# Moving the second sequence's mixer attention from the head into the steps of the first sparse run

## The chip, the cores and the metric

The kernel runs on the 8 cores of one Trainium2 chip. The batch of 16 sequences is cut in eight: each core computes two sequences, called A and B here (n = 0 and 1 in the code), with all weights, and no core talks to another. The time is that of the slowest core, in microseconds (us) of the device. A core has five engines that each run their own list of instructions in order: TensorE (PE, matmul and transpose), VectorE (DVE), ScalarE (ACT, activations and copies), GpSimd (POOL) and SyncE (SP, which issues the DMAs). They wait for each other by semaphores.

## The reference

Each sequence has 256 tokens of 128 channels. Six blocks follow each other, each on the layer norm of x:

```
x = x + 0.5 * ffn(ln(x))       # one 128x128 matmul, with a folded low-rank part
x = x + mixer(ln(x))           # L0_attn
x = x + 0.5 * ffn(ln(x))
x = x + 0.5 * sparse(ln(x))    # L1_ffn
x = x + gla(ln(x))             # gated linear attention, a recurrence
x = x + 0.5 * sparse(ln(x))
```

The mixer is a recurrence and then an attention of 16 heads of 8 channels over its result:

```
M = g_t * M + k_t v_t;  h_t = q_t M          # sequential over t
Q, K = _l2norm(h Wq + bq), _l2norm(h Wk + bk);  V = x Wv + bv
attn = softmax(Q K * softplus(temp));  out = (attn V) Wo + bo
```

The sparse block is an attention of 8 heads of 64 channels with a causal mask, in which every token and head takes one of 8 value experts and one of 8 output experts, by the largest gate:

```
gates = sigmoid(x w_gate);  gm = one_hot(argmax(gates)) * gates
values = einsum(gm, value_experts, x);  attn = softmax(causal(q k))
out = einsum(gm, output_experts, attn values).sum(heads)
```

## The kernel before

All weights and activations stay in SBUF. The five engines' programs are written out step by step. A stage (ffn, mixer front, mixer end, sparse front, gla) is a generator for each engine that yields a number ahead of each of its steps; `Beside` runs the steps of one or more stages whose numbers are reached when another, main stage calls `until(point)`. The numbers are tables at the head of the file (`B_FRONT_AT`, `A_END_AT`, `FFN_AT` and so on), one tuple for each engine. So the order on each engine is fixed by hand, and an instruction whose semaphore is late holds all that is behind it on its engine.

The order of the program is: the first ffn of both sequences; the mixer's front for A as main stage with B's front as side (15 steps, `FRONT_STEPS`, lines 1524 to 1533); A's attention with the rest of B's front beside it; B's attention with A's mixer end, A's second ffn and A's sparse front beside it; then four sparse runs, `MOE_RUNS` (r = 0 and 2 for A, 1 and 3 for B), each with a side stage: B's mixer end and ffn beside run 0, the gla of A beside run 1 and of B beside run 2, nothing beside run 3. Towards the end of a run the sparse front of the next one stands between its steps (`following`).

The mixer's front, for each sequence: projections, eight value channels in four chunks (PE L435, DVE products L450 and scans L459), the state times q (L468 on POOL for the first half and on DVE for the second), its sum on PE (L478), projected rows (PE L569, DVE L697), squares and their sums (ACT L636, DVE L704, L705), an inverse root (ACT L196, L197, DVE L202 to L204), scaling (L710, L711), high and low parts of q and k (DVE L719 to L722, ACT L644), then turned (PE transposes L583, copies ACT L649 and DVE L726). The attention (`attention_tensor`, `attention_scalar`) goes by pairs of heads: scores of two heads (PE L756), one exponential for each head (ACT L805), and two pairs later a weighing of four heads (PE L774), whose result ScalarE copies (L796). The mixer's end turns it back (PE L822), divides (DVE L850, L853), projects out (PE L835) and adds to x (DVE L859).

A sparse run: for each of four pairs of heads the masked score rows (PE L1041 to L1047), the row maximum (DVE L1223) and the exponential (ACT L1159), with one expert value of three matmuls (PE L1062 to L1064, selected by DVE L1217) behind each head; then eight turned probabilities (PE L1081, ACT L1168), each with another expert value; a weighing (PE L1093); and sixteen steps of spreading (PE L1110), picking (DVE L1247) and output matmuls (PE L1119); last the sum into x (DVE L1252). The sparse front makes the norm, 24 projection matmuls for q and k (PE L921 to L923) and the gate logits (PE L949), from which VectorE makes the one-hot choice (L1001 to L1012) that the selections need.

On GpSimd stand the power of the norms (L170), the split of weights into a high and a low part (L311 and L315; ScalarE makes the high parts, L298 and L303), and the spreading pattern (L288). SyncE loads nine packs of weights at the start and stores x at the end; its list is the same before and after.

## Time and profile before

| what | value |
|---|---|
| time, median of 2 runs | 323.75 us (323.01 to 324.5) |
| time of the profiled execution | 323.59 us |
| its span, slowest core (7) | 321.8 us, mean granted clock 0.878 |
| PE busy | 266.5 us, 83% of the span |
| DVE busy | 208.8 us, 65% |
| ACT busy | 126.5 us, 39% |
| POOL busy | 63.9 us, 20% |
| chain that ended last | PE 57%, DVE 28%, ACT 6%, issue 5% |
| DMA | 7.87 MB, all but the output in the first 30 us |

The span runs from a core's first to its last instruction. "Busy" is the time in which an engine had an instruction in work; where PE is at 1.2 GHz the same matmuls are busy for longer. The chain is followed back from the last instruction, so its shares say which engine's work lay on the path that set the end. The clock is the share of 2.4 GHz that TensorE was granted, 0.5 being 1.2 GHz.

### The profile page before, as it was taken

Reading aid. Unit: us, or ns where it says so; the run is one execution under the profiler, and the core shown is the slowest. Engines: PE = TensorE matmul, PEld = TensorE weight load, DVE = VectorE, ACT = ScalarE, POOL = GpSimd, SP = SyncE. Lnnn points to the kernel's source line nnn. Section 1 sums busy time; section 2 is a strip of 40 time slices with the busy share of each in tenths; the row PEclk is TensorE's granted clock in tenths of the full one; section 3 lists DMA queues with packets and bytes.
Section 4 is the critical chain, followed back from the end, with each engine's and each line's share of the span. In section 5 each row is a group of like instructions: output and inputs, shape, how many; then the busy total and the mean of one; then the engine's idle time right before and its main releaser. Section 6 shows DMA issues by size and latency. Waiting matters only on the chain.

```text
span 321.8 us, 4849 instructions; the slowest of 8 cores (315.4 to 321.8 us)
## 1 busy us (share of the span) xinstructions
PE 266.5 (83%) x1846; PEld 204.9 (64%) x1846; DVE 208.8 (65%) x456; ACT 126.5 (39%) x360; POOL 63.9 (20%) x75
## 2 busy tenths in 40 slices
PE   1677501757989989999999879899997989999996
PEld 0455301523444766889976758797675879868896
DVE  3649898455132089656585988648599764786563
ACT  2154310526666636710336833132684313267100
POOL 3302085660001001101000452200035310001000
...
DMA packets 2247, 7.87 MB, mean 24 GB/s; under 512 B 176, under 2 KB 1328, under 8 KB 1968
## 3 DMA queue, kind: packets, MB, share of 16 engines
...
q8 instruction: 14, 0.23, 0.3%
...
## 4 chain that ended last, share of the span: by engine, by line
PE 57%; DVE 28%; ACT 6%; issue 5%; DMA 2%; POOL 1%; SPq 0%; DVEq 0%; ACTq 0%
PE bank L1119 16%; DVE all_M L459 6%; DVE mixer_vaug L1217 5%; PE bank L1110 4%; PE bank L774 4%; PE bank L1062 3%; PE bank L1093 3%; PE bank L583 2%; DVE moe_minus_max L1223 2%; PE bank L756 2%; PE bank L1064 2%; PE bank L1063 2%; PE bank L1081 2%; PE bank L921 2%; DMA all_pack_ffn<-in_ffn 2%
## 5 line engine op out<-in xcount | busy, mean ns | idle before, releaser
L1217 DVE COPY_PREDICATED mixer_vaug<-moe_onehot,bank 128x512 f32<-128x512 uint32 x64 | 45.0, 724 | 9.3 <-PE bank L1064 9.2
L1119 PE MATMUL bank<-all_pack_moe_o,all_turned_place 128*128 128x128 f32 x352 | 46.4, 275 | 0.0
L1119 PEld LDWEIGHTS bank<-all_pack_moe_o,all_turned_place 128*128 128x128 f32 x352 | 43.0, 191 | 0.0
L1159 ACT ACTIVATE mixer_probs<-bank,moe_minus_max 128x128 f32<-128x128 f32 x64 | 26.0, 415 | 35.5 <-DVE moe_minus_max L1223 35.5
L1247 DVE TENSOR_TENSOR all_turned_place<-bank,mixer_probs 128x512 f32<-128x512 f32 x44 | 29.7, 685 | 13.0 <-PE bank L1110 8.3
L1062 PE MATMUL bank<-all_experts_high,moe_n_high 128*128 128x512 f32 x64 | 30.3, 474 | 3.9 <-DVE mixer_vaug L1217 3.9
L1110 PE MATMUL bank<-moe_picksT,moe_spread 128*128 128x256 f32 x128 | 29.8, 318 | 0.5
L170 POOL TENSOR_TENSOR all_rstd<-all_var_eps,all_minus_half 128x2 f32<-128x2 f32 x12 | 8.4, 699 | 106.2 <-DVE all_var_eps L165 106.1
L1168 ACT ACTIVATE all_turned_place<-bank,moe_top_gate 128x256 f32<-128x256 f32 x64 | 23.4, 420 | 9.9 <-PE bank L1081 9.8
L459 DVE TENSOR_TENSOR_SCAN all_M<-all_decay,all_kv 128x256 f32<-128x256 f32 x32 | 26.1, 855 | 0.0
L1063 PE MATMUL bank<-all_low_moe_v,moe_n_high 128*128 128x512 f32 x64 | 25.2, 394 | 0.0
L805 ACT ACTIVATE mixer_probs<-bank,all_exp_shift 128x512 f32<-128x512 f32 x32 | 20.8, 687 | 11.2 <-PE bank L756 11.2
L1064 PE MATMUL bank<-all_experts_high,moe_n_low 128*128 128x512 f32 x64 | 25.1, 392 | 0.0
L1247 DVE TENSOR_TENSOR moe_picked<-bank,mixer_probs 128x512 f32<-128x512 f32 x20 | 13.8, 688 | 13.2 <-PE bank L1110 13.1
L1110 PEld LDWEIGHTS bank<-moe_picksT,moe_spread 128*128 128x128 f32 x128 | 19.5, 191 | 3.5 <-DVE all_turned_place L1247 1.9
L1119 PE MATMUL bank<-all_pack_moe_o,moe_picked 128*128 128x128 f32 x160 | 21.1, 275 | 0.0
L583 PE MATMUL bank<-all_pack_ffn,mixer_parts 128*128 128x128 f32 x32 | 7.9, 427 | 15.8 <-DVE mixer_parts L722 14.7
L468 POOL TENSOR_TENSOR all_prod<-all_M,all_qT 128x1024 f32<-128x1024 f32 x6 | 14.2, 2374 | 30.5 <-DVE all_M L459 30.5
L1223 DVE TENSOR_REDUCE moe_minus_max<-bank 128x1 f32<-128x128 f32 x64 | 18.4, 350 | 2.7 <-PE bank L1047 2.6
L1119 PEld LDWEIGHTS bank<-all_pack_moe_o,moe_picked 128*128 128x128 f32 x160 | 19.5, 191 | 0.0
L1062 PEld LDWEIGHTS bank<-all_experts_high,moe_n_high 128*128 128x128 f32 x64 | 12.0, 188 | 11.5 <-DVE mixer_vaug L1217 7.7
L583 PEld LDWEIGHTS bank<-all_pack_ffn,mixer_parts 128*128 128x128 f32 x32 | 6.3, 224 | 17.6 <-DVE mixer_parts L722 15.8
(205 smaller groups left out, 510.5 us busy)
## 6 DMA issues: line engine op xcount, KB each, us to landing
...
```

Source lines behind the costliest of these rows:

```text
L459: dve.tensor_tensor_scan(s.M[:, e, :], s.decay[:, n, :], s.kv[:, e, :], 0.0, ALU.mult, ALU.add).then_inc(s.scan_done, 1)
L805: act.activation(s.probs[:, at % (2 * LANES), :], k.bank[SCORE_BANKS[at % 3]][:, :], ACT.Exp, bias=k.exp_shift[:, h:h + 1]).then_inc(s.exp ...
L1062: pe.matmul(out, high, k.experts_high[:, e, :], start=True, stop=False)
L1063: pe.matmul(out, high, k.experts_low[:, e, :], start=False, stop=False)
L1064: pe.matmul(out, low, k.experts_high[:, e, :], start=False, stop=True).then_inc(s.experts_ready, 1)
L1110: ins = pe.matmul(s_banks[g % 2][:, j * T:(j + 1) * T], s.spread[:, p, e + j, :], s.picksT[:], start=True, stop=True)
L1119: ins = pe.matmul(acc[:, t * C:(t + 1) * C], s.picked[g % 3][:, j, t * P:(t + 1) * P], w["moe_o"][:, p, e + j, :], start=(g == 0 and j == ...
L1159: ins = act.activation(s.probs[:, h, at], s_banks[h % 3][:, at], ACT.Exp, bias=s.minus_max[:, h, t:t + 1], accum_out=s.sums[:, t * EH + h: ...
L1168: ins = act.activation(s.probsT[:, h, at], s_banks[h % 2][:, at], ACT.Copy, scale=s.top_gate[:, t * EH + h:t * EH + h + 1])
L1217: dve.copy_predicated(s.values[:, t, :, :], s.onehot[:, t, :, e:e + 1].bitcast(U32).broadcast_to([P, EH, EK]), e_banks[j % 2][:, :].rearra ...
L1223: ins = dve.tensor_reduce(s.minus_max[:, h, t:t + 1], s_banks[h % 3][:, t * P:t * T + P], AX_X, ALU.max, negate=True)
L1247: dve.tensor_tensor(s.picked[g % 3], s_banks[g % 2][:, :].rearrange("p (j t) -> p j t", t=T), s.oT[:, g // (NE // 2), :].unsqueeze(1).broa ...
```

## The change

B's attention is no longer the main stage of a part of its own. A's whole path (front, attention, end, ffn, sparse front) is now one list of steps 0 to 44, `first`, and B's (front, attention, end, ffn) another, `second`, which goes on as the side stage of run 0 with its numbers from 100. Three of B's eight score pairs, six of its sixteen exponentials and its first weighing stay in the head, before run 0's first step; the other five score pairs, ten exponentials and seven weighings stand in run 0, at its steps 1 to 14. B's end and ffn follow them, at steps 15 to 21 instead of 0 to 10. B's turns (steps 38 and 39) stand beside A's end. B's scores go through two PSUM banks where there were three, its sums through one where there were two, and its probabilities lie in the place of the recurrence's states; it has its own turned q and k and its own values.

On GpSimd the splits of the q and k weights wait for A's parts and B's first product stands behind them; the expert splits follow, and the spreading pattern comes after A's ffn and sparse front. In every sparse front the gate logits stand ahead of the projections.

```diff
-B_FRONT_AT = {"tensor": (2, 4, 6, 7, 9, 10, 10, 13, 15, 17, 19, 24, 27), "scalar": (3, 4, 4, 4, 4, 17, 18, 19, 21, 25),
-              "vector": (1, 2, 5, 8, 9, 10, 13, 14, 15, 15, 15, 16, 16, 16, 18)}
+TURN, RUN = 36, 100
+B_FRONT_AT = {"tensor": (2, 4, 6, 9, 10, 10, 12, 23, 22, 24, 26, 38, 39), "scalar": (3, 4, 4, 4, 4, 24, 26, 28, 32, 39),
+              "vector": (1, 2, 7, 8, 12) + (14,) * 8 + (39, 40)}
...
+B_ATTENTION_AT = {"tensor": (40, 40, 42, 42, 43, 44, 101, 102, 103, 104, 105, 106, 107, 108, 109, 110, 111, 112, 113, 114),
+                  "scalar": (41, 41, 43, 43, 44, 44, 102, 103, 104, 105, 106, 107, 108, 109, 110, 111, 114)}
+END_AT = {"tensor": (115, 116, 117), "scalar": (116,), "vector": (115, 117)}
+FFN_AT = {"tensor": (119, 121), "scalar": (119,), "pool": (117, 118), "vector": (117, 118, 121)}
...
-SCORE_BANKS, SUM_BANKS = (5, 6, 7), (0, 1)
+SCORE_BANKS, SUM_BANKS = ((5, 6, 7), (5, 6)), ((0, 1), (7,))
...
-    for n in range(B):
-        query_states(pool, s, n, 0)
+    query_states(pool, s, 0, 0)
+    pool.wait_ge(s.parts_ready, 1)
+    split_whole(pool, k)
+    query_states(pool, s, 1, 0)
...
-        if of(n, heads[1], H) >= 3:
-            pe.wait_ge(s.exp_done, of(n, heads[1], H) - 2)
+        if n and pair == 0:
+            pe.wait_ge(s.exp_done, of(n, 0, H))
+        elif heads[1] >= len(banks):
+            pe.wait_ge(s.exp_done, of(n, heads[1] + 1 - len(banks), H))
...
-            if g == 0 and n:
-                pe.wait_ge(s.on_ready, n)
-            elif g >= 2:
-                pe.wait_ge(s.oT_ready, of(n, g - 1, GROUPS))
+            if g >= len(sums):
+                pe.wait_ge(s.oT_ready, of(n, g + 1 - len(sums), GROUPS))
...
     for pair in range(H // 2 + lag):
+        yield at[2 * pair]
         if pair < H // 2:
             scores(pair)
-        beside.until(first + 2 * pair)
+        yield at[2 * pair + 1]
         if pair >= lag:
             weigh((pair - lag) // TILES, (pair - lag) % TILES)
...
-    pe.wait_ge(s.low_ready, r + 1)
-    for b in (1, 0):
-        project(b, k.bank[Q_BANKS[b]], k.query_parts, s.q_psum)
-    yield at[2]
...
+    pe.wait_ge(s.nT_ready, r + 1)
     for t in range(TILES):
         ins = pe.matmul(k.bank[LOGIT_BANKS[later]][:, t * EH * NE:(t + 1) * EH * NE], s.nT[:, n, t * P:(t + 1) * P],
                         k.w["moe_gate"], start=True, stop=True)
     ins.then_inc(s.logits_psum, 1)
+    yield at[2]
+    pe.wait_ge(s.low_ready, r + 1)
+    if r == 0:
+        pe.wait_ge(k.whole_split, 2)
+    for b in (1, 0):
+        project(b, k.bank[Q_BANKS[b]], k.query_parts, s.q_psum)
...
             mixer_front_pool(pool, k, mixer)
-            split_pool(pool, k)
+            split_experts(pool, k)
+            Beside(ffn_pool(pool, k, ffn, 2), moe_front_pool(pool, k, moe, 0, (0, 0))).until(END)
             spread_pool(pool, k, moe)
-            Beside(ffn_pool(pool, k, ffn, 2), moe_front_pool(pool, k, moe, 0, (0, 0))).until(END)
```

Three places show the order as it was and is. The first is VectorE in the head, from A's projected rows on (`mixer_qk`; `mixer_ss` and `mixer_rs` are the inverse root's small tiles, `all_kv` and `all_M`, later `all_states`, are chunks of B). Before:

```order
L697 TENSOR_TENSOR mixer_qk<-bank,all_pack_mix_back 128x2x2x128
L450 SCALAR_TENSOR_TENSOR all_kv<-bank,all_pack_mix_front,all_kT 128x256 x2
L459 SCALAR_TENSOR_TENSOR all_M<-all_decay,all_kv 128x256 x2
L704 TENSOR_REDUCE mixer_ss<-mixer_qk_sq 128x64
L705 TENSOR_SCALAR mixer_ss<-mixer_ss 128x64
L450 SCALAR_TENSOR_TENSOR all_kv<-bank,all_pack_mix_front,all_kT 128x256 x2
L459 SCALAR_TENSOR_TENSOR all_M<-all_decay,all_kv 128x256 x2
L202 TENSOR_TENSOR mixer_rs<-mixer_guess,mixer_ss 128x64
L203 SCALAR_TENSOR_TENSOR mixer_rs<-mixer_rs,mixer_guess 128x64
L204 SCALAR_TENSOR_TENSOR mixer_rs<-mixer_rs,mixer_guess 128x64
L710 TENSOR_TENSOR mixer_rs<-mixer_rs,all_l_scale 128x64
L711 TENSOR_TENSOR mixer_qk<-mixer_qk,mixer_rs 128x512
```

After:

```order
L714 TENSOR_TENSOR mixer_qk<-bank,all_pack_mix_back 128x2x2x128
L721 TENSOR_REDUCE mixer_ss<-mixer_qk_sq 128x64
L722 TENSOR_SCALAR mixer_ss<-mixer_ss 128x64
L205 TENSOR_TENSOR mixer_rs<-mixer_guess,mixer_ss 128x64
L206 SCALAR_TENSOR_TENSOR mixer_rs<-mixer_rs,mixer_guess 128x64
L207 SCALAR_TENSOR_TENSOR mixer_rs<-mixer_rs,mixer_guess 128x64
L727 TENSOR_TENSOR mixer_rs<-mixer_rs,all_l_scale 128x64
L728 TENSOR_TENSOR mixer_qk<-mixer_qk,mixer_rs 128x512
L736 CAST mixer_parts<-mixer_qk 128x64x8
L737 TENSOR_TENSOR mixer_parts<-mixer_qk,mixer_parts 128x64x8
L739 TENSOR_TENSOR mixer_parts<-mixer_qk,mixer_parts 128x32x16
L462 SCALAR_TENSOR_TENSOR all_states<-bank,all_pack_mix_front,all_kT 128x256 x2
```

B's two chunks that stood behind the rows and the sums have moved behind A's parts (`mixer_parts`).

The second is GpSimd in the head (`all_prod` is the state times q, `all_low_moe_front` and `all_low_moe_v` are the low parts of the weights). Before:

```order
L468 TENSOR_TENSOR all_prod<-all_M,all_qT 128x1024 x2
L664 TENSOR_TENSOR all_x<-all_x,all_pack_mix_back 128x256 x2
L311 TENSOR_TENSOR all_low_moe_front<-all_pack_moe_front,all_query_high 128x512
L311 TENSOR_TENSOR all_low_moe_front<-all_pack_moe_front,all_key_high 128x512
L315 TENSOR_TENSOR all_low_moe_v<-all_pack_moe_v,all_experts_high 128x512 x8
L288 CAST moe_spread<-all_pack_moe_masks 128x1024 x4
L170 TENSOR_TENSOR all_rstd<-all_var_eps,all_minus_half 128x2
```

After:

```order
L480 TENSOR_TENSOR all_prod<-all_states,all_qT 128x1024
L315 TENSOR_TENSOR all_low_moe_front<-all_pack_moe_front,all_query_high 128x512
L315 TENSOR_TENSOR all_low_moe_front<-all_pack_moe_front,all_key_high 128x512
L480 TENSOR_TENSOR all_prod<-all_states,all_qT 128x1024
L681 TENSOR_TENSOR all_x<-all_x,all_pack_mix_back 128x256 x2
L323 TENSOR_TENSOR all_low_moe_v<-all_pack_moe_v,all_experts_high 128x512 x8
L173 TENSOR_TENSOR all_rstd<-all_var_eps,all_minus_half 128x2
L368 TENSOR_TENSOR all_x<-all_x,all_b_ffn 128x256
L173 TENSOR_TENSOR all_rstd<-all_var_eps,all_minus_half 128x2
L1001 TENSOR_TENSOR moe_n_low<-all_nT,moe_n_high 128x256
L292 CAST moe_spread<-all_pack_moe_masks 128x1024 x4
```

The splits of q and k weights stand between the two products, and the spreading pattern (`moe_spread`) stands behind A's `moe_n_low`.

The third is run 0 on TensorE and ScalarE, at its second pair of heads (`mixer_second_turned` and `all_states` are B's turned q and k and B's probabilities after the change). TensorE before:

```order
L1044 MATMUL bank<-mixer_parts 128x128 x2
L1047 MATMUL bank<-mixer_parts 128x256 x2
L1062 MATMUL bank<-all_experts_high,moe_n_high 128x512
L1063 MATMUL bank<-all_low_moe_v,moe_n_high 128x512
L1064 MATMUL bank<-all_experts_high,moe_n_low 128x512
L830 MATMUL bank<-all_pack_ffn,mixer_on 128x128 x2
L1062 MATMUL bank<-all_experts_high,moe_n_high 128x512
L1063 MATMUL bank<-all_low_moe_v,moe_n_high 128x512
L1064 MATMUL bank<-all_experts_high,moe_n_low 128x512
L835 MATMUL bank<-all_pack_mix_back,mixer_onT 128x128 x2
```

TensorE after:

```order
L1061 MATMUL bank<-moe_kT,moe_qT 128x128 x2
L1064 MATMUL bank<-moe_kT,moe_qT 128x256 x2
L1079 MATMUL bank<-all_experts_high,moe_n_high 128x512
L1080 MATMUL bank<-all_low_moe_v,moe_n_high 128x512
L1081 MATMUL bank<-all_experts_high,moe_n_low 128x512
L773 MATMUL bank<-mixer_second_turned 128x256 x4
L1079 MATMUL bank<-all_experts_high,moe_n_high 128x512
L1080 MATMUL bank<-all_low_moe_v,moe_n_high 128x512
L1081 MATMUL bank<-all_experts_high,moe_n_low 128x512
L789 MATMUL bank<-all_states,mixer_second_vaug 32x256 x4
```

ScalarE before, run 0's first heads:

```order
L1159 ACTIVATE mixer_probs,moe_sums<-bank,moe_minus_max 128x128
L1159 ACTIVATE mixer_probs,moe_sums<-bank,moe_minus_max 128x256
L1159 ACTIVATE mixer_probs,moe_sums<-bank,moe_minus_max 128x128
L1159 ACTIVATE mixer_probs,moe_sums<-bank,moe_minus_max 128x256
L842 ACTIVATE mixer_onT<-bank 128x256
L1159 ACTIVATE mixer_probs,moe_sums<-bank,moe_minus_max 128x128
L1159 ACTIVATE mixer_probs,moe_sums<-bank,moe_minus_max 128x256
```

ScalarE after, from its second head on:

```order
L1176 ACTIVATE mixer_probs,moe_sums<-bank,moe_minus_max 128x128
L1176 ACTIVATE mixer_probs,moe_sums<-bank,moe_minus_max 128x256
L823 ACTIVATE all_states<-bank,all_exp_shift 128x512
L1176 ACTIVATE mixer_probs,moe_sums<-bank,moe_minus_max 128x128
L1176 ACTIVATE mixer_probs,moe_sums<-bank,moe_minus_max 128x256
L823 ACTIVATE all_states<-bank,all_exp_shift 128x512
L813 ACTIVATE mixer_oT<-bank 128x256
L1176 ACTIVATE mixer_probs,moe_sums<-bank,moe_minus_max 128x128
L1176 ACTIVATE mixer_probs,moe_sums<-bank,moe_minus_max 128x256
L823 ACTIVATE all_states<-bank,all_exp_shift 128x512
```

Behind each expert value of three matmuls there now stands a score pair or a weighing of B's attention, and behind each head's two row exponentials one of B's (L823), with a copy of B's sums (L813) now and then.

## Rows read from the trace of the kernel before

**Rows 1.** Spans of the cores, and their mean granted TensorE clock.

```profile
core 3: 315.4 us, clock 0.919
...
core 7: 321.8 us, clock 0.878
```

**Rows 2.** Stretches: busy us (x instructions) by engine; clock, DMA share, GB/s.

```profile
88.00:94.00 6.00, 4.33 (x40) 2.89 (x42) 1.26 (x6) 3.74 (x8) 0.00 (x0) 1.00 0.00 0
94.00:106.00 12.00, 12.00 (x80) 5.28 (x78) 3.75 (x16) 7.86 (x15) 2.74 (x4) 0.51 0.01 1
111.00:114.00 3.00, 3.00 (x32) 2.21 (x32) 0.40 (x2) 1.93 (x6) 0.00 (x0) 0.95 0.00 0
```

**Rows 3.** Timeline (start, us, instruction) of DVE, sequence A's chain.

```profile
30.50 0.69 DVE L427 TENSOR_TENSOR all_v_parts<-bank,all_v_parts 64x512 fp32r<-64x512 f32 x1
...
38.37 0.69 DVE L697 TENSOR_TENSOR mixer_qk<-bank,all_pack_mix_back 128x512 f32<-128x512 f32 x1 [1.53 <-PE bank L569]
...
46.94 1.21 DVE L202 TENSOR_TENSOR mixer_rs<-mixer_guess,mixer_ss 128x64 f32<-128x64 f32 x1
...
54.61 0.69 DVE L722 TENSOR_TENSOR mixer_parts<-mixer_qk,mixer_parts 128x512 fp32r<-128x512 f32 x1
```

**Rows 4.** The same of DVE, sequence B's twin of that chain.

```profile
71.88 0.69 DVE L697 TENSOR_TENSOR mixer_qk<-bank,all_pack_mix_back 128x512 f32<-128x512 f32 x1 [3.66 <-PE bank L569]
...
74.79 0.23 DVE L202 TENSOR_TENSOR mixer_rs<-mixer_guess,mixer_ss 128x64 f32<-128x64 f32 x1 [0.61 <-ACT mixer_guess L197]
...
77.62 0.68 DVE L722 TENSOR_TENSOR mixer_parts<-mixer_qk,mixer_parts 128x512 fp32r<-128x512 f32 x1
```

**Rows 5.** The same of POOL, the weight splits and the spread.

```profile
44.83 1.64 POOL L311 TENSOR_TENSOR all_low_moe_front<-all_pack_moe_front,all_query_high 128x512 fp32r<-128x512 f32 x1
...
48.04 4.92 POOL L315 TENSOR_TENSOR all_low_moe_v<-all_pack_moe_v,all_experts_high 128x512 fp32r<-128x512 f32 x4
...
64.33 5.44 POOL L288 CAST moe_spread<-all_pack_moe_masks 128x1024 fp32r<-128x1024 bf16 x4
```

**Rows 6.** The same of PE, A's turns, attention, end and projections.

```profile
58.49 1.97 PE L583 MATMUL bank<-all_pack_ffn,mixer_parts 128*128 128x128 f32 x8 [1.18 <-ACT mixer_turned L649]
...
61.93 0.80 PE L756 MATMUL bank<-mixer_turned 32*128 32x256 f32 x4 [0.62 <-DVE mixer_turned L726]
...
68.03 1.08 PE L478 MATMUL bank<-all_prod,all_pack_mix_back 128*32 128x256 f32 x8 [3.57 <-DVE all_prod L468]
...
89.98 1.10 PE L822 MATMUL bank<-all_pack_ffn,mixer_oT 128*128 128x128 f32 x8
...
106.28 0.58 PE L921 MATMUL bank<-moe_n_high,all_query_high 128*128 128x256 f32 x1
...
111.35 0.28 PE L923 MATMUL bank<-moe_n_low,all_key_high 128*128 128x256 f32 x1
```

**Rows 7.** The same of DVE, run 0's first row maximum and last sum.

```profile
116.43 1.15 DVE L1223 TENSOR_REDUCE moe_minus_max<-bank 128x1 f32<-128x128 f32 x4
...
162.92 0.42 DVE L1252 SCALAR_TENSOR_TENSOR all_x<-bank,all_x 128x256 f32<-128x256 f32 x1 [0.84 <-PE bank L1119]
```

**Rows 8.** The same of PE in run 0, first turned probabilities, weighing.

```profile
127.54 0.55 PE L1081 MATMUL bank<-all_pack_ffn,mixer_probs 128*128 128x128 f32 x3
...
137.64 2.82 PE L1093 MATMUL bank<-all_turned_place,mixer_vaug 128*64 128x256 f32 x32 [0.18 <-DVE mixer_vaug L1217]
```

**Rows 9.** All engines, run 3, which has nothing beside it.

```profile
281.50 1.15 DVE L1223 TENSOR_REDUCE moe_minus_max<-bank 128x1 f32<-128x128 f32 x4 [0.40 <-PE bank L1047]
...
282.16 0.37 ACT L1159 ACTIVATE mixer_probs<-bank,moe_minus_max 128x128 f32<-128x128 f32 x1 [1.08 <-DVE moe_minus_max L1223]
...
284.30 1.15 DVE L1223 TENSOR_REDUCE moe_minus_max<-bank 128x1 f32<-128x128 f32 x4 [0.40 <-PE bank L1047]
```

**Rows 10.** PE, a weighing of two groups; ACT, two exponentials of attention.

```profile
88.42 1.07 PE L774 MATMUL bank<-mixer_probs,mixer_vaug 128*32 128x256 f32 x16 [0.64 <-ACT mixer_probs L805]
...
90.00 1.27 ACT L805 ACTIVATE mixer_probs<-bank,all_exp_shift 128x512 f32<-128x512 f32 x2
```

210 lines of the change are left out of this document (102 added, 108 removed).

## The prediction

> **What bounds the kernel now.** I read the spans of the cores first, then the granted clock by stretch, then the timelines of each engine. The slowest core ends at 321.8 us at a mean clock of 0.878, the quickest at 315.4 us at 0.919, with the same instructions [rows 1]: what differs is how long TensorE is at 1.2 instead of 2.4 GHz in the head. On the slowest core the granted clock is 0.51 from 94 to 106 us, although TensorE is then busy all the time; a short piece, 88 to 94 us, is at 1.00, and from 111 us it is back up (0.95) [rows 2]. The 24 projections between start 0.22 us apart (106.28 to 111.35 us) [rows 6], which is the low clock again. The slowest core counts, so I work on it.
>
> The program is a head (up to the first row maximum of sparse run 0 at 116.43 us), run 0 from there to its sum into x at 162.92 us [rows 7], so 46.5 us, and three more runs that the change barely touches. In the head sequence A's chain decides: projected rows on VectorE at 38.37, parts done at 55.3 [rows 3], scores from 61.93, heads turned back at 89.98, expert projections from 106.28 us [rows 6]. Run 0 is bound by TensorE, with a loop TensorE, VectorE, ScalarE, TensorE behind its scores [rows 9].
>
> **The change, part by part, against this execution's 323.59 us** (span 321.8 us, 1.8 us around it; the median of the runs is 323.75). Each step says when A gets there.
>
> 1. *Weight splits behind A's parts.* From 44.83 us GpSimd runs ten splits (two of 1.64 us, eight of 1.23 us) [rows 5], and VectorE's smallest operations beside them take 1.21 us where B's twins, with GpSimd idle, take 0.23 us [rows 3, 4]. Four such steps, two of B's chunks of products and scans and the wide multiply lie between A's projected rows and its parts: 16.9 us from 38.37 to 55.3. B's same chain, 71.88 to 78.30 us, needs 6.4 us [rows 4]. After the change, A's chain has neither B's chunks nor a split beside it. It also starts 0.9 us earlier, as A's last chunk goes ahead of B's value split (0.69 us) [rows 3] and its softplus sum. Parts at 44.0 us, **11.3 us earlier**. Scores follow 6.6 us after the parts as now, at 50.6.
>
> The row shows the price (1.21 against 0.23 us). The Trainium skill, SBUF — State Buffer, "Who interferes with whom", says that a VectorE instruction with two SBUF inputs contends with a GpSimd instruction that reads SBUF, the loser blocked for a whole instruction. By it the stall is moved, not removed: the splits would now hold B's scans, and the spread copies the gates. The trace agrees with the page on the small operations.
>
> 2. *What the splits now stand beside.* After A's parts, B's remaining three chunks run under GpSimd's splits and first product. I take a pair of contended chunks at 3.4 us instead of 2.1, which ends B's second product at about 60.4 us, 9.8 us into A's scores. TensorE in its new order comes to the sum that needs it after 9.4 us of its own work, so this costs 0.8 us; nothing if the scans are free, about 5 if every one waits twice. Behind that wait on TensorE stand A's scores, so it would be paid in full. The spread copies (four in 5.44 us) [rows 5] now start after the low part of A's norm, beside the gate chain; that chain may lose 3 us, but the key projections and the first rows cover it, since the logits come first.
>
> 3. *A's attention.* Now 61.93 to 89.98, 28.05 us [rows 6]. B's two turns (1.97 us each [rows 6]) leave it, the 3.57 us wait for B's product [rows 6] is replaced by the 0.8 above, and B's value rows (four matmuls; half of a turn's eight, 1.0 us) enter: 22.3 us. The head groups are turned back at 73.0 us.
>
> 4. *A's end to its projections.* Now 16.3 us. B's turns stand here now, the second one waits for ScalarE's copy of the first and is queued in front of A's dense matmul: 3.0 us. The turning back was at 2.4 GHz (1.10 us [rows 6]) and is at 1.2 if the clock has not risen: 0.9. Logits and a B score pair go ahead of the projections, 2.0 us, and B's steps that stood in front of A's give back 2.2. Sum 20.0 us: query projections from 93.0.
>
> 5. *Projections to the first row maximum.* Now 10.15 us. The 24 projections keep their 5.1 us, but B's score pair 2 between them waits for two exponentials that ScalarE does behind the query copies: 1.9 us; it takes 0.8, a group of weighing 1.1, rows at the low clock 2.2. Against that, the gates no longer come last. 11.2 us: first maximum at 104.2, **12.2 us earlier than now**.
>
> 6. *Clock in the head.* Between the scores' middle and their end TensorE gets B's value rows, both sums and the projected rows without a gap, a stretch like the one after which the clock rose at 87 us on this core. I count on one such piece at the high clock, a few us around the turn back: −2.5. None would be 0; high throughout, as on core 3, whose whole span is 6.4 us shorter [rows 1], −6.4.
>
> 7. *Run 0, scores.* A row pair without anything beside takes 2.80 us (281.50 to 284.30) [rows 9]. Added per pair are a B score pair, four matmuls of 256 columns at 0.107 us (half of 0.213, the projections' spacing), 0.43 us, and a B weighing group, 0.54 us (sixteen matmuls in 1.07) [rows 10]. But B's scores have two banks, so pair k waits for both exponentials of pair k−1, and ScalarE does the second of these behind the row exponentials of this run's third head. That chain: rows end to ScalarE 0.7, two row exponentials 0.8, one B exponential 0.6 [rows 9, 10], 2.25 us in all, while TensorE has one expert value, 0.7 us, to do: **1.5 us of waiting in each of three pairs**. So 3.75 + 5.3 + 5.3 + 4.1 = 18.5 us up to the first turned probabilities, where now it takes 11.2 (116.35 to 127.54) [rows 7, 8]. +7.3. Queued behind the wait are expert values and the next rows, and VectorE and ScalarE wait for those.
>
> 8. *Run 0, turns.* Now 10.1 us (127.54 to 137.64) [rows 8]. The last score pair (0.43, again with a wait of 0.8), three weighing groups (1.6) and the turning back (1.0) enter, the ffn steps (0.6) leave: 13.15. +3.05.
>
> 9. *Run 0, outputs.* B's end and its ffn come here. VectorE now waits for the out projection before it makes the first picked tile, then does the add and statistics: TensorE's third spread comes 2.7 us later; the norm's wait for GpSimd 0.4, matmuls 0.6. +3.7.
>
> 10. *The rest.* TensorE starts run 0 at 1.2 GHz or nearly: +1.0 (0 to 3). Logits ahead of projections at the three run boundaries fill a short wait for the low part: −0.4. Own buffers, banks and semaphores: nothing, no instruction's size changes.
>
> Sum: −12.2 − 2.5 + 7.3 + 3.05 + 3.7 + 1.0 − 0.4 = −0.05; 323.59 − 0.05 gives **323.5 us**. The head gets shorter by some 15 us and run 0 longer by about 14.
>
> **Rivals.**
> *The run absorbs attention (chance 0.25).* If the waits of steps 7 to 9 are hidden, because B's exponentials get ahead on ScalarE, run 0 costs only TensorE's own time: five score pairs at 0.43 and seven groups at 0.54, 5.9 us, in place of 14. Then 323.5 − 8.1 = 315.4. For it: the end steps and ffn cost run 0 little now; VectorE and ScalarE have room (ACT 39% of the span). Against it: a plain run is already bound by the same loop, with a gap of only 0.4 us on VectorE [rows 9].
>
> *The clock falls for good (chance 0.13).* From about 73 to 93 us TensorE has short steps with VectorE and ScalarE between; after such a piece the clock went from 1.00 to 0.51 at 94 us and stayed there through 17 us of busy work, to 111 us [rows 2, 6]. The change thins just this part and puts a wait between the two halves of the projections. If run 0 begins at 1.2 GHz and stays there, its expert values and rows, 14 us of work up to the turns, double. Price: half a us for each us it stays low; slower than 330.2 us if it is low for over 13 us of run 0. Then about 331. Against it: on this core it rose within 5 us of the projections' start.
> The Trainium skill, TensorE: Matmul & The Clock Gate, "HAM oscillation — how this bites in real kernels", says that a TensorE whose bursts are parted by long waits drops its clock and pays the warm-up each time. By that rule this rival would be the outcome; the trace agrees that it falls after the thin piece, not that it stays.
>
> *The head does not shorten as said (chance 0.1).* If B's chain under the splits is late by 5 us (step 2), it delays A's attention and then the reciprocal queued behind B's parts on VectorE: 328.5.
>
> **How the numbers follow.** The forecast, head and run cancelling within 319 to 328 us, has 0.52. Two per cent, about what a measurement of this kernel can tell from no change, is 6.5 us: under 317.3 counts as faster, over 330.2 as slower. The absorbing rival is mostly faster (0.22 of 0.25), the forecast holds 0.02 of faster by a clock that stays high; slower is the clock rival and a little of the late head. Faster 0.24, same 0.62, slower 0.14. The range for 8 in 10 goes from 315.4, the absorbing rival, to 329.5, short of the clock rival: 315.5 to 329.5; the forecast's own is 319 to 328.
>
> **What would show it.** Right: VectorE's L205 to L727 at 0.22 us each and L739 ending near 44; first L773 near 50.6; L839 near 73; first L1240 near 104; in run 0 rows of TensorE's L773 with a wait for ScalarE's L823 of about 1.5 us, three times; first L1098 18 us after the first maximum; first L1269 about 60 us after it. Wrong: a run 0 under 54 us (the waits are hidden), scores of A later than 53 us (the splits hold it), or a clock of 0.5 beyond the first rows of run 0.

## The result and the profile after

The changed kernel takes 326.1 us in the median of 20 runs, where the kernel before, run beside it, takes 323.82 us in the median of 19: the ratio is 1.0073, with a 95% interval of 1.0049 to 1.0097. That is a little slower than before, beyond what the interval leaves to noise. It is inside the range of the prediction and 2.6 us above its figure, but the forecast was no change. One of the 20 runs took 1304.8 us, with two of its cores four times slower than the rest, and the ratios leave out such slow runs. A ratio is formed from the single runs, so it is not quite that of the two medians.

The trace shown is of another execution of the same kernel (e1 below), since the one profiled first is the one of 1304.8 us. Its slowest core is core 1. The view of the spans, to be read beside [rows 1]:

```profile
core 1: 323.9 us, clock 0.884
core 2: 318.1 us, clock 0.925
```

Core 7 took 321.8 us before; core 1 takes 323.9 now. The same busy time by stretch and granted clock as [rows 2], for core 1:

```profile
66.00:70.00 4.00, 2.49 (x32) 0.95 (x28) 3.09 (x9) 2.79 (x7) 0.00 (x0) 0.92 0.00 0
70.00:84.00 14.00, 9.10 (x36) 7.20 (x36) 4.93 (x16) 2.65 (x6) 1.42 (x2) 0.50 0.00 1
84.00:94.00 10.00, 6.23 (x26) 4.89 (x26) 6.05 (x17) 3.36 (x8) 5.42 (x6) 0.54 0.00 1
98.00:102.00 4.00, 4.00 (x28) 2.32 (x21) 1.40 (x5) 2.13 (x7) 0.00 (x0) 0.74 0.02 4
100.60:113.60 13.00, 10.33 (x74) 5.58 (x78) 6.90 (x18) 8.33 (x30) 0.00 (x0) 1.00 0.00 0
102.00:114.00 12.00, 9.33 (x71) 4.72 (x70) 5.90 (x14) 7.58 (x28) 0.00 (x0) 0.99 0.00 0
114.00:118.00 4.00, 3.64 (x19) 2.11 (x15) 1.73 (x6) 0.97 (x5) 0.00 (x0) 0.60 0.00 0
142.00:146.00 4.00, 4.00 (x27) 4.00 (x27) 0.69 (x1) 0.38 (x1) 0.00 (x0) 0.69 0.01 4
```

From 70 to 94 us TensorE is at 0.50 to 0.54, with work in 65% and 62% of the time. The clock rises among the projections, is low once more up to 100.1 us, and is back at 1.00 when run 0 begins at 100.60 us. Inside run 0 it falls again: 0.60 from 114 to 118 us, 0.69 from 142 to 146. Before, nothing in run 0 was low.

The timeline of VectorE in the head, sequence A's chain, which answers [rows 3], and one pair of B's scans under a split:

```profile
36.32 0.67 DVE L714 TENSOR_TENSOR mixer_qk<-bank,all_pack_mix_back 128x512 f32<-128x512 f32 x1
...
39.21 0.22 DVE L205 TENSOR_TENSOR mixer_rs<-mixer_guess,mixer_ss 128x64 f32<-128x64 f32 x1 [0.61 <-ACT mixer_guess L200]
...
42.04 0.68 DVE L739 TENSOR_TENSOR mixer_parts<-mixer_qk,mixer_parts 128x512 fp32r<-128x512 f32 x1
...
50.29 3.27 DVE L471 TENSOR_TENSOR_SCAN all_states<-all_decay,all_states 128x256 f32<-128x256 f32 x2
```

L205 (L202 before) takes 0.22 us, not 1.21. The parts are done at 42.72 us (55.3 before), and the stretched scans stand behind them. The timeline of TensorE, which answers [rows 6] and [rows 8]: first scores, turning back, the key turn in front of A's feed-forward matmul, query projections, run 0's score pairs of B, first turned probabilities, weighing, and two of the spreads:

```profile
49.37 0.79 PE L773 MATMUL bank<-mixer_first_turned 32*128 32x256 f32 x4 [1.04 <-DVE mixer_first_turned L743]
...
70.47 1.97 PE L839 MATMUL bank<-all_pack_ffn,mixer_oT 128*128 128x128 f32 x8 [0.48 <-ACT mixer_oT L813]
...
80.88 1.97 PE L598 MATMUL bank<-all_pack_ffn,mixer_parts 128*128 128x128 f32 x8 [1.45 <-ACT mixer_second_turned L664]
...
82.64 1.06 PE L349 MATMUL bank<-all_w_ffn,all_nT 128*128 128x128 f32 x4
...
90.37 0.58 PE L936 MATMUL bank<-moe_n_high,all_query_high 128*128 128x256 f32 x1
...
106.69 0.50 PE L773 MATMUL bank<-mixer_second_turned 32*128 32x256 f32 x4 [1.33 <-ACT all_states L823]
...
112.08 0.50 PE L773 MATMUL bank<-mixer_second_turned 32*128 32x256 f32 x4 [1.35 <-ACT all_states L823]
...
118.57 0.50 PE L773 MATMUL bank<-mixer_second_turned 32*128 32x256 f32 x4 [0.93 <-ACT all_states L823]
...
120.46 0.55 PE L1098 MATMUL bank<-all_pack_ffn,mixer_probs 128*128 128x128 f32 x3
...
134.32 2.82 PE L1110 MATMUL bank<-all_turned_place,mixer_vaug 128*64 128x256 f32 x32
...
139.90 0.50 PE L1127 MATMUL bank<-moe_picksT,moe_spread 128*128 128x256 f32 x2 [2.12 <-DVE all_turned_place L1264]
...
148.22 0.51 PE L1127 MATMUL bank<-moe_picksT,moe_spread 128*128 128x256 f32 x2 [1.11 <-DVE all_turned_place L1264]
```

And the first row maximum and the last sum of run 0 on VectorE, which answer [rows 7]:

```profile
100.60 1.15 DVE L1240 TENSOR_REDUCE moe_minus_max<-bank 128x1 f32<-128x128 f32 x4 [6.58 <-PE bank L1064]
...
165.69 0.42 DVE L1269 SCALAR_TENSOR_TENSOR all_x<-bank,all_x 128x256 f32<-128x256 f32 x1 [0.85 <-PE bank L1136]
```

So the head ends at 100.60 instead of 116.43 us, 15.8 us earlier, and run 0 takes 65.1 instead of 46.5 us, 18.6 more. Run 0 divides into the scores (up to the first turned probabilities), the turns (up to the weighing) and the outputs:

| us | before | predicted | core 1 now | quickest core now (2) |
|---|---|---|---|---|
| head, to the first row maximum | 116.43 | 101.7 (104.2, and the clock's −2.5) | 100.60 | 97.43 |
| scores | 11.1 | 18.5, and 1.0 low clock | 19.86 | 18.77 |
| turns | 10.1 | 13.15 | 13.86 | 13.86 |
| outputs | 25.3 | 29.0 | 31.37 | 29.89 |

### The profile page after: what moved, and what is told of

Read it like the earlier page. It is cut to its first block, busy times and chain, and to the rows that moved or that the text cites. A ratio compares the mean times of both kernels' runs of the same rounds, so it can differ in the third digit from the quotient of the medians.

```text
span 1303.0 us, 4850 instructions; the slowest of 8 cores (320.8 to 1303.0 us)
## 1 busy us (share of the span) xinstructions
PE 1274.0 (98%) x1846; PEld 950.6 (73%) x1846; DVE 204.6 (16%) x456; ACT 128.3 (10%) x360; POOL 62.4 (5%) x76
## 4 chain that ended last, share of the span: by engine, by line
PE 97%; DVE 1%; ACT 1%; DMA 0%; issue 0%; POOL 0%; SPq 0%; DVEq 0%; ACTq 0%
PE bank L1136 26%; PE bank L1079 7%; PE bank L1127 7%; PE bank L1081 6%; PE bank L1080 6%; PE bank L1098 5%; PE bank L1110 5%; PE bank L789 3%; PE bank L1064 3%; PE bank L1061 2%; PE bank L773 2%; PE bank L936 2%; PE bank L422 2%; PE bank L938 2%; PE bank L598 2%; PE bank L490 2%
## 5 line engine op out<-in xcount | busy, mean ns | idle before, releaser
L1136 PE MATMUL bank<-all_pack_moe_o,all_turned_place 128*128 128x128 f32 x352 | 248.7, 1043 | 0.0
L1136 PEld LDWEIGHTS bank<-all_pack_moe_o,all_turned_place 128*128 128x128 f32 x352 | 245.7, 955 | 0.0
L1127 PE MATMUL bank<-moe_picksT,moe_spread 128*128 128x256 f32 x128 | 127.2, 1195 | 3.2 <-DVE all_turned_place L1264 3.2
L1079 PE MATMUL bank<-all_experts_high,moe_n_high 128*128 128x512 f32 x64 | 129.7, 2026 | 0.0
L1136 PE MATMUL bank<-all_pack_moe_o,moe_picked 128*128 128x128 f32 x160 | 113.1, 1045 | 0.0
L1136 PEld LDWEIGHTS bank<-all_pack_moe_o,moe_picked 128*128 128x128 f32 x160 | 111.8, 952 | 0.0
L1127 PEld LDWEIGHTS bank<-moe_picksT,moe_spread 128*128 128x128 f32 x128 | 100.9, 937 | 14.8 <-issue 10.1
L1081 PE MATMUL bank<-all_experts_high,moe_n_low 128*128 128x512 f32 x64 | 107.0, 1671 | 0.0
L1080 PE MATMUL bank<-all_low_moe_v,moe_n_high 128*128 128x512 f32 x64 | 106.6, 1666 | 0.0
L1098 PE MATMUL bank<-all_pack_ffn,mixer_probs 128*128 128x128 f32 x96 | 74.0, 1046 | 0.0
## 6 DMA issues: line engine op xcount, KB each, us to landing
all_pack_moe_o<-in_moe_o SPq DMA_DIRECT2D x1, 2048.0 KB, 21.2
```

The lines of the kernel that those rows point to most:

```text
L1079: pe.matmul(out, high, k.experts_high[:, e, :], start=True, stop=False)
L1080: pe.matmul(out, high, k.experts_low[:, e, :], start=False, stop=False)
L1081: pe.matmul(out, low, k.experts_high[:, e, :], start=False, stop=True).then_inc(s.experts_ready, 1)
L1098: ins = pe.transpose(s_banks[h % 2][:, b * P:(b + 1) * P], s.probs[:, h, b * P:(b + 1) * P], w["ident"])
L1127: ins = pe.matmul(s_banks[g % 2][:, j * T:(j + 1) * T], s.spread[:, p, e + j, :], s.picksT[:], start=True, stop=True)
L1136: ins = pe.matmul(acc[:, t * C:(t + 1) * C], s.picked[g % 3][:, j, t * P:(t + 1) * P], w["moe_o"][:, p, e + j, :], start=(g == 0 and j == ...
```

## The experiments

All times are medians beside runs of the kernel before (323.5 to 324.0 us in these comparisons); a ratio is to the runs of that kernel, with its 95% interval. "Score phase" is the stretch from the first row maximum to the first turned probabilities.

**e1: the changed kernel again** (no edit).

> The changed kernel once more, unedited, for an undisturbed trace. Theory (the waits of the second sequence's score pairs in run 0, with the clock falling between them, and a longer output phase, cost what the head gained): first row maximum near 99 us, run 0 about 65 us from there to its sum into x, three waits of 1.3 to 1.4 us of TensorE's L773 for ScalarE's L823, time near 326 us. Rival (the extra time of run 0 belongs to that one execution): run 0 near 60 us and the time near 323.5 us.

326.23 us, ratio 1.0114 (1.0049 to 1.0179). The waits are there: 1.33, 1.35 and 0.93 us on core 1 in the rows above, and 1.33 to 1.35 us three times on the cores whose clock held. The eight cores differ in a telling way. Three of them need 18.75 to 18.77 us for the score phase, near the forecast's 18.5; the other five need 19.7 to 21.2 us, with the same instructions and the clock low in one or two pieces of it. The execution profiled first agrees: of the six cores that were not four times slower one needs 18.8 us and five need 20.6 to 21.2. Outputs take 29.9 us on five cores and 31.2 to 31.4 on three; on core 1 the clock was low behind the third spread's wait.

**e2: B's exponentials one place earlier on ScalarE.**

```diff
-                  "scalar": (41, 41, 43, 43, 44, 44, 102, 103, 104, 105, 106, 107, 108, 109, 110, 111, 114)}
+                  "scalar": (41, 41, 43, 43, 44, 44, 101, 102, 103, 104, 105, 106, 107, 108, 109, 110, 114)}
```

> One row of the table of step places: the second sequence's exponentials 6 to 15 each one place earlier on ScalarE, so that the second exponential of a pair stands behind the row exponential of head 1, 3, 5 instead of 2, 4, 6. Theory (the 1.3 to 1.4 us waits of L773 for L823 come from that place, and they thin TensorE so that the clock falls): the three waits go, 4 us, and the low clock inside run 0 with them, up to 4 more: 318 to 322 us, faster than both kernels. Rival 1 (ScalarE's row exponentials now wait behind B's and hold VectorE and the rows in return): waits move to TensorE's row matmuls and the time stays within 1.5 us of 326. Rival 2 (the clock falls because of the head, not of these waits): only the 4 us, 322 us, with the granted clock still low in the score phase.

319.42 us, ratio 0.9873 (0.9832 to 0.9915). Not one row of L773 in run 0 has a wait left. Stretches of its slowest core, 7, and its first turned probabilities:

```profile
102.00:114.00 12.00, 12.00 (x98) 6.52 (x90) 7.66 (x19) 9.33 (x35) 0.00 (x0) 1.00 0.00 1
114.00:118.00 4.00, 4.00 (x36) 2.45 (x29) 2.09 (x4) 3.77 (x11) 1.35 (x4) 1.00 0.00 0
...
114.20 0.55 PE L1098 MATMUL bank<-all_pack_ffn,mixer_probs 128*128 128x128 f32 x3
```

TensorE is busy throughout at a clock of 1.00, the score phase is 14.5 us on every core (14.53 to 14.56) and the turns 13.05. That is 4.2 us less than the 18.75 with waits and an even clock, and 5.3 less than core 1's 19.86: the waits of step 7 are real, and where they stand the clock adds to them. The head and the outputs are as they were (first row maximum at 98.2 to 100.5 us, outputs 29.9 us on five cores and 31.2 on three). Nothing came back on the rows (rival 1).

**e7: the waits kept, but filled.**

```diff
+        if n and pair >= 4:
+            pe.wait_ge(s.exp_done, of(n, heads[0] + 1 - len(banks), H))
+            for _ in range(6 if pair < 7 else 3):
+                pe.matmul(k.bank[banks[0]][:, 0:P], k.w["ident"], k.w["ident"], start=True, stop=True)
```

> The changed kernel with its waits left in place but filled: before the second sequence's score pairs 4, 5 and 6 TensorE makes six, before pair 7 three matmuls of 128 columns whose results are overwritten by the scores, work added that computes nothing. Theory (the clock falls inside run 0 because TensorE stands still in these waits): the granted clock stays at 1.00 from 102 us on every core, first row maximum to first turned probabilities is 18.7 to 19 us on every core instead of 18.75 to 21.2, and the time falls to 324 to 325 us although work is added. Rival (the clock falls for what the head did, whatever fills the waits): the spread between cores stays at 18.8 to 21.2 us, and the time at 326 or above.

323.79 us, ratio 0.9999 (0.9978 to 1.0019). Stretches of core 1:

```profile
102.00:114.00 12.00, 11.99 (x92) 8.09 (x91) 5.82 (x16) 6.17 (x22) 0.00 (x0) 1.00 0.00 0
114.00:118.00 4.00, 4.00 (x33) 2.83 (x32) 1.75 (x4) 3.13 (x12) 0.00 (x0) 1.00 0.02 6
```

The score phase is 18.72 to 18.79 us on all eight cores. Twenty-one matmuls of no use make the kernel 2.4 us faster, because each core then keeps 2.4 GHz where five of eight had lost it. So the low clock in the score phase comes from TensorE's standing still there and not from the head, and it costs up to 2.4 us on top of the waits' own 4.2. The outputs, which were not filled, still take 31.2 us on four cores and 29.9 on the others.

**e3: VectorE's addition to x behind the first picked tile.**

```diff
-END_AT = {"tensor": (115, 116, 117), "scalar": (116,), "vector": (115, 117)}
-FFN_AT = {"tensor": (119, 121), "scalar": (119,), "pool": (117, 118), "vector": (117, 118, 121)}
+END_AT = {"tensor": (115, 116, 117), "scalar": (116,), "vector": (115, 118)}
+FFN_AT = {"tensor": (120, 122), "scalar": (120,), "pool": (118, 119), "vector": (118, 119, 122)}
```

> In run 0 VectorE makes the first picked tile before it adds the mixer's output to x (one place later in the table, and the feed-forward steps behind it one place later too). Theory (TensorE's third spread waits 2.1 us and a later one 1.1 us for VectorE because the add and the statistics stand in front of the picked tiles): the third spread's wait falls under 0.5 us and the run is 1.5 to 2.5 us shorter, 324 us. Rival (the output phase is bound by VectorE's own work, eleven instructions of 0.69 us and the norm between them): the wait only moves to a later spread, and the time stays at 326.

324.12 us, ratio 1.0021 (0.9991 to 1.0051). The third and the fourth spread on core 1, and VectorE beside them:

```profile
135.31 0.48 PE L1127 MATMUL bank<-moe_picksT,moe_spread 128*128 128x256 f32 x2
137.67 0.51 PE L1127 MATMUL bank<-moe_picksT,moe_spread 128*128 128x256 f32 x2 [0.99 <-DVE all_turned_place L1264]
...
134.29 0.69 DVE L1264 TENSOR_TENSOR all_turned_place<-bank,mixer_probs 128x512 f32<-128x512 f32 x1 [2.25 <-ACT mixer_probs L1194]
135.59 0.42 DVE L876 TENSOR_TENSOR all_x<-all_x,bank 128x256 f32<-128x256 f32 x1 [0.61 <-PE bank L852]
136.93 0.69 DVE L1264 TENSOR_TENSOR all_turned_place<-bank,mixer_probs 128x512 f32<-128x512 f32 x1
```

The third spread (135.31) does not wait any more, as the theory had it. But the fourth waits 0.99 us, since the second picked tile (136.93) now stands behind the addition and its statistics: the rival was right for half of the wait. The later wait of 1.11 us is still there. Outputs are 28.74 to 28.77 us on every core, 1.1 us less than 29.9 and 2.6 less than core 1's 31.37: behind the shorter wait the clock fell on no core.

**e4 and e5: which part shortened the head.** First, in the changed kernel all splits made at once behind A's product, ahead of A's parts:

```diff
     query_states(pool, s, 0, 0)
-    pool.wait_ge(s.parts_ready, 1)
     split_whole(pool, k)
+    split_experts(pool, k)
     query_states(pool, s, 1, 0)
...
             mixer_front_pool(pool, k, mixer)
-            split_experts(pool, k)
```

> In the changed kernel GpSimd makes all ten splits at once behind the first sequence's product, without waiting for its parts, and the second sequence's product after them: the splits stand beside the first sequence's small VectorE operations again. Theory (the neighbourhood of the splits stretched that chain): VectorE's L205 to L727 at 1.2 us each instead of 0.22, the parts at 47 to 49 us instead of 43.2, the first scores and the first row maximum later by 4 to 6 us, and the time 329 to 332 us. Rival (the gain of the head came from taking the second sequence's chunks out of that chain and not from GpSimd): the head stays within 1.5 us, and the time at 326.

330.74 us, ratio 1.0241 (1.0185 to 1.0297). VectorE on core 1, a pair of A's last scans, projected rows, L205, parts:

```profile
37.82 2.57 DVE L471 TENSOR_TENSOR_SCAN all_states<-all_decay,all_states 128x256 f32<-128x256 f32 x2
...
40.31 0.66 DVE L714 TENSOR_TENSOR mixer_qk<-bank,all_pack_mix_back 128x512 f32<-128x512 f32 x1
...
44.16 0.64 DVE L205 TENSOR_TENSOR mixer_rs<-mixer_guess,mixer_ss 128x64 f32<-128x64 f32 x1 [0.61 <-ACT mixer_guess L200]
...
47.40 0.69 DVE L739 TENSOR_TENSOR mixer_parts<-mixer_qk,mixer_parts 128x512 fp32r<-128x512 f32 x1
```

The parts are 5.4 us later (48.09 against 42.72) and the first row maximum is at 102.2 to 104.5 us instead of 97.4 to 100.6. The time is as the theory had it; the place is not. Of the chain behind the projected rows only L722 (1.16 us, 0.19 in the changed kernel) and L205 (0.64) are stretched; 4.0 of the 5.4 us are already there at the projected rows. About 2.6 of those are A's last scans, which the splits now meet (2.57 us for the last pair, 1.26 in the changed kernel); 1.4 stand there before the first split, a difference between two executions.

The other way round, the kernel before with one wait more in front of its splits:

```diff
 def split_pool(pool, k):
 
+    pool.wait_ge(k.mixer.parts_ready, 1)
```

> The kernel before with one wait more: GpSimd starts its ten weight splits when the first sequence's parts are ready, nothing else is moved and the attention stays in the head. Theory (the splits beside the first sequence's small VectorE operations are a cost of their own, about 4 to 5 us of the head): VectorE's L202 to L722 of the first sequence at 0.22 us each, its parts at 50 to 51 us instead of 55.3, the first row maximum 3 to 5 us earlier, and 319 to 321 us. Rival (in the kernel before, the splits then stand beside the second sequence's chain, for which TensorE already waits 3.6 us): the wait of TensorE for the second product grows by what the parts gained and the time stays within 1.5 us of 323.5.

318.41 us, ratio 0.983 (0.9794 to 0.9867). On its slowest core, 6:

```profile
39.43 0.69 DVE L698 TENSOR_TENSOR mixer_qk<-bank,all_pack_mix_back 128x512 f32<-128x512 f32 x1 [1.53 <-PE bank L570]
...
47.22 0.22 DVE L203 SCALAR_TENSOR_TENSOR mixer_rs<-mixer_rs,mixer_guess 128x64 f32<-128x64 f32 x1
...
49.79 0.69 DVE L723 TENSOR_TENSOR mixer_parts<-mixer_qk,mixer_parts 128x512 fp32r<-128x512 f32 x1
...
63.69 1.08 PE L479 MATMUL bank<-all_prod,all_pack_mix_back 128*32 128x256 f32 x8 [4.04 <-DVE all_prod L469]
```

The small operations take 0.22 us, the parts are done at 50.5 (55.3 before), TensorE's wait for B's product grows only from 3.57 to 4.04 us, and the first row maximum comes at 110.78 at the latest (116.43). One line gives 5.5 us. From A's projected rows to its parts it is now 11.0 us, where it was 16.9 and where the changed kernel needs 6.4: of the 10.5 us that the change takes out of this chain, 5.9 are the splits. The other 4.6 are B's chunks and B's product on GpSimd, beside which L705 took 1.92 us instead of 0.19.

Beside the kernel before, late splits without the move give −5.5 us, the move without late splits +7.2, both together +2.3 to +2.7. (In e4 the splits stand earlier than they did in the kernel before, so its figure is not exactly that of the move alone.) The gain in time is that of the splits; the attention's move, as placed, costs more than it brings. Well placed it brings something: the kernel of 315.8 us below, with both, is 2.6 us quicker than e5.

**e8: the gate logits last again**, in the changed kernel:

```diff
-LOGIT_BANKS = E_BANKS, ((4, 2), (6, 5)), (1, 7)
+LOGIT_BANKS = E_BANKS, ((4, 2), (6, 5)), (3, 7)
...
-            elif h == 1:
-                pe.wait_ge(s.gate_exp_ready, 1)
```

(and the logits' block behind the two projections, on TensorE and ScalarE)

> The changed kernel with the gate logits behind the query and key projections again, as the kernel before has them (their bank too, and the wait for the gates' exponentials at the second head's rows gone). Theory (logits first takes the gate chain off the path of the first expert select and fills a short wait at the run boundaries, 0.4 us): time 326.5 to 329 us, with a wait of VectorE's first row maximum or select for the gate chain after the projections. Rival (the order of the logits costs or gives nothing, as the select has room behind the rows): within 0.7 us of 326.2.

330.68 us, ratio 1.0168 (1.0099 to 1.0238): dearer than the theory's 0.3 to 2.8 us. The first row maximum is at 99.3 to 101.1 us, 1.2 us later in the mean of the cores, but the score phase takes 19.6 to 24.3 us, and on every core TensorE is still at 1.2 GHz when run 0 begins.

**e6: both orders mended**: e2's row, and the additions two and three places later ("vector": (115, 119) and (119, 120, 124), with the feed-forward steps of the others at 121 and 123, GpSimd's at 118 and 119).

> The exponentials of the second sequence one place earlier on ScalarE, and in run 0 VectorE's two additions to x two and three places later, each behind picked tiles that TensorE already waits for. Theory (the two costs are independent): no wait of L773 in run 0, no wait of over 0.5 us of L1127 for the add, first row maximum at 98 to 100, run 0 in 55 to 56 us instead of 57.5, and 316 to 317.5 us. Rival (the later additions are late for the next run's norm): what the output phase gains is lost at run 1's start, and the time stays at 319.4.

315.81 us, ratio 0.9763 (0.9725 to 0.9801). Scores 14.54, turns 13.05, outputs 27.47 us, run 0 in 55.0 to 55.1 us on every core. Neither of the two waits for picked tiles is left, and the clock fell on no core in run 0. The gains add up and nothing is lost at run 1's start.

**e9: the same with the logits last.**

> Exponentials one place earlier and additions later, as in the kernel of 315.8 us, and the gate logits behind the projections again. Behind the changed kernel the same edit cost 4.5 us, most of it in the score phase of run 0, where the clock fell on more cores (19.6 to 24.3 us to the first turned probabilities). Theory (what the late gates cost by themselves is small, and the rest was the clock, which falls only beside the waits of the score pairs): the score phase stays under 15.5 us on every core and the time is 316.5 to 318 us. Rival (the gate chain itself is on the path by the full amount): the first row maximum or the score phase is 4 us later on every core and the time is 320 us or more.

319.74 us, ratio 0.9865 (0.9838 to 0.9893): the theory missed. On cores 3 and 6 the score phase takes 17.1 us, on cores 0, 4 and 7 13.4, and the spans go from 309.9 to 317.1 us. Core 6, where run 0 begins at 100.30 us:

```profile
98.00:102.00 4.00, 4.00 (x21) 2.40 (x19) 3.40 (x11) 1.44 (x5) 0.00 (x0) 0.50 0.01 4
102.00:106.00 4.00, 4.00 (x23) 2.02 (x23) 1.27 (x2) 2.45 (x7) 0.00 (x0) 0.50 0.00 0
110.00:114.00 4.00, 4.00 (x32) 2.19 (x34) 2.53 (x6) 2.91 (x11) 0.00 (x0) 1.00 0.00 0
```

At an even clock the logits' place costs nothing that these spans show: the three cores with 13.4 us end at 309.9 to 312.6 us, those of the kernel of 315.8 us at 311.4 to 314.0. On core 6 TensorE enters run 0 at 1.2 GHz and stays there to about 106 us. That no score pair of run 0 waits here refutes the theory's "only beside these waits": a low clock can also come into run 0 from the head. With the logits last TensorE waits 1.55 us for GpSimd's low part in front of the query projections; whether this is why the clock is low more often isn't shown.

**e10: the key turn behind A's feed-forward matmul**, on the kernel of 315.8 us:

```diff
-B_FRONT_AT = {"tensor": (2, 4, 6, 9, 10, 10, 12, 23, 22, 24, 26, 38, 39), "scalar": (3, 4, 4, 4, 4, 24, 26, 28, 32, 39),
-              "vector": (1, 2, 7, 8, 12) + (14,) * 8 + (39, 40)}
+B_FRONT_AT = {"tensor": (2, 4, 6, 9, 10, 10, 12, 23, 22, 24, 26, 38, 40), "scalar": (3, 4, 4, 4, 4, 24, 26, 28, 32, 39),
+              "vector": (1, 2, 7, 8, 12) + (14,) * 8 + (40, 41)}
```

> The kernel of 315.8 us with the second sequence's key turn behind the first sequence's feed-forward matmul on TensorE, and its copy by VectorE behind that sequence's addition and statistics. Theory (the key turn, 1.97 us with a wait of 1.45 us for ScalarE's query copy, stands in front of the matmul that the first sequence waits for, 3 us as the prediction had it): L349 starts 3 us earlier against L839, the first row maximum comes 1.5 to 3 us earlier, 313 to 314.5 us. Rival (turn, copy and score pair 0 now stand in front of the next norm's transposes, L190): the wait only moves there, and the time stays within 0.8 us of 315.8.

313.89 us, ratio 0.9693 (0.9662 to 0.9723). On core 3, A's turning back, its matmul, then the turn:

```profile
71.92 1.97 PE L839 MATMUL bank<-all_pack_ffn,mixer_oT 128*128 128x128 f32 x8 [0.48 <-ACT mixer_oT L813]
...
81.36 1.22 PE L349 MATMUL bank<-all_w_ffn,all_nT 128*128 128x128 f32 x4 [0.47 <-ACT all_nT L356]
...
82.37 1.93 PE L598 MATMUL bank<-all_pack_ffn,mixer_parts 128*128 128x128 f32 x8
```

From L839 to L349 it is 9.4 us, where it was 12.2 (70.47 to 82.64 above): of step 4's 3.0 us for the turns, 2.7 were in front of this matmul. The kernel's time falls by 1.9 us.

**e11 and e12: TensorE's waits in the head filled**, on the kernel of 315.8 us, with 39 matmuls that compute nothing, as in e7, into a free bank; then e10 and filling together, with 31 of them:

```diff
+def fill(pe, k, count):
+    for _ in range(count):
+        pe.matmul(k.bank[0][:, 0:P], k.w["ident"], k.w["ident"], start=True, stop=True)
```

(and calls of it at seven places between A's turning back and the key projections)

> The kernel of 315.8 us with filling matmuls (128 columns, results overwritten, computing nothing) in TensorE's waits between the first sequence's turn back and the key projections: 2, 7, 6, 2, 10, 3 and 9 of them, 8 us of added work at 2.4 GHz. Theory (the clock is at 0.50 from 70 to 94 us because TensorE stands still for a third of that stretch, and filling keeps it up as it did in run 0): granted clock near 1.00 from 64 us on to the first row maximum, turns and projections at half their duration, the first row maximum 1 to 4 us earlier and 312 to 315 us. Rival (the clock does not stay up, and the fillers at 1.2 GHz are longer than the waits): the first row maximum 3 to 6 us later, 319 to 322 us.

313.58 us, ratio 0.9673 (0.9632 to 0.9714). Core 3:

```profile
66.00:70.00 4.00, 3.17 (x25) 1.15 (x24) 2.12 (x6) 2.84 (x7) 0.00 (x0) 0.74 0.00 0
74.00:78.00 4.00, 3.68 (x31) 3.50 (x32) 1.56 (x8) 0.38 (x1) 0.54 (x1) 1.00 0.00 0
86.00:90.00 4.00, 3.42 (x28) 2.96 (x27) 1.47 (x3) 2.23 (x6) 2.82 (x4) 1.00 0.02 6
94.00:98.00 4.00, 3.79 (x32) 2.23 (x32) 1.41 (x5) 2.91 (x8) 0.00 (x0) 1.00 0.00 0
```

On this core the clock stays at 1.00 from 70 us on, on the slowest, core 7, from 78 us. The same core of the kernel of 315.8 us, unfilled:

```profile
74.00:94.00 20.00, 12.11 (x51) 9.45 (x51) 8.31 (x24) 5.81 (x12) 6.85 (x8) 0.50 0.00 0
```

From the turning back to the first row maximum it is 24.4 us (72.21 to 96.59) on core 3, against 29.0 on the same core unfilled (69.22 to 98.24).

> The later key turn (313.9 us alone) and the filled head (313.6 us alone) together: 2, 8, 2, 8, 3 and 8 matmuls of 128 columns that compute nothing, in TensorE's waits between the first sequence's turn back and the key projections, the key turn behind the feed-forward matmul. Theory (the turn costs waiting and the low clock costs duration, so that the two add up but for the turn's own half): first row maximum at 93 to 96 us on every core with the granted clock at 1.00 from 70 us on, run 0 at 55.05 us, 311 to 312.5 us. Rival (both shorten the same stretch, which VectorE, GpSimd and ScalarE then set): 313 to 314 us.

311.06 us, ratio 0.9601 (0.9555 to 0.9646), the fastest version: first row maximum at 92.2 to 95.2 us, run 0 in 55.0 to 55.1. On cores 2 and 7, the slowest two, the clock was still low in part of the stretch (0.68 and 0.72 from 70 to 84 us), so "1.00 on every core" did not hold.

## Why the prediction was right and wrong

*Steps 1 and 2, right and sized short.* Parts at 42.7 against 44.0, L205 to L727 at 0.22, scores at 49.4 against 50.6. The chain from the projected rows to the parts takes 6.4 us, as said; it starts 2.0 us earlier than before, where 0.9 was said. B's chunks came out as said (B's product done at 58.95, 60.4 forecast), and TensorE did not wait for it at all (0.8 forecast). The Trainium skill, SBUF — State Buffer, "Who interferes with whom", says that a VectorE instruction with two SBUF inputs contends with a GpSimd instruction that reads SBUF. The trace agrees, and e4 and e5 show both halves of what step 1 drew from it: the contention is moved, and where splits meet VectorE's scans these double (1.26 to between 2.57 and 3.27 us a pair).

*Steps 3 to 5, right.* Attention of A 21.1 us (22.3), its end to the projections 19.9 (20.0), these to the first maximum 10.2 (11.2). Steps 1 to 6 together gave −15.8 us, where −14.7 stood.

*Step 6, a high piece came, its size stays open.* The piece (0.92 from 66 to 70 us) ended just before the turning back at 70.47 us, which took 1.97 us at the low clock (1.10 us before, at the high one). No run shows what it was worth, so the −2.5 is neither confirmed nor refuted. The clock was thought of as a matter of the head.

*Step 7, right in mechanism and wait.* Three waits of 1.33 to 1.35 us where the clock held, against 1.5, and a score phase of 18.75 us there, against 18.5. (The terms of its chain add up to 2.1 us, not to the 2.25 that it gives, and the phase took 11.1 us before, not 11.2.) What it left out is that the same waits take the clock down on some cores: 1.1 us on core 1, 2.4 on core 5. Step 10 has 1.0 us of low clock, but for the start of run 0, and on core 1 the clock was back at 1.00 by then. That the two figures agree is luck.

*Step 8, sized short.* +3.8 us against +3.05 (its terms add up to 3.23): TensorE's own share is +2.95 (e2, without the wait), of which 2.4 were counted; the last pair's wait of 0.7 was as said.

*Step 9, the step that failed.* It put the outputs at +3.7 us; they took +6.1 on core 1. The third spread's wait was smaller than said (2.12 against 2.7). But the second addition to x makes another wait of 1.11 us, for which the step had 0.4 (for the norm, another place), TensorE's own added work takes 1.4 instead of 0.6, and 1.5 us are the clock, which fell behind the first wait and for which the step had nothing. e3 took 2.6 us of it back by order alone, e6 3.9.

*The clock beside the waits has no term in the sum.* Steps 7 and 9 price their waits as time alone. A clock of 0.5 beyond the first rows of run 0 was the prediction's own sign of being wrong, and it came on five of eight cores. In e7, where only the waits of the score pairs are filled, the kernel takes as long as the one before (ratio 0.9999), which is what the forecast said of the whole change.

Against the head's extra 1.1 us, the 3.5 us of run 0 (0.4 in the scores, 0.7 in the turns, 2.4 in the outputs) leave 2.4 of the 2.6 us by which the result is above the forecast. So the figure came out nearer than its terms, since the errors of the head and of run 0 have opposite signs. The rest of the program is 0.7 us shorter on these two cores (0.4 forecast).

Of the rivals, the absorbing run was a real possibility that the kernel misses by a few places in its tables. e2 hides the waits of step 7, at 57.5 us for run 0 on the cores with an even clock and 319.4 us in all; e6 hides those of step 9 too, and its 315.8 us are the rival's 315.4. The clock that falls for good did not come: it falls and rises again within the same phase. The late head did not come either.

*Not asked by the prediction:* what the parts would do alone. It summed a head that gains and a run that loses, and took both for the attention's. About a third of the head's gain is one line on GpSimd (e5), worth 5.5 us by itself.
